# One rounding copy and one store of cross attention stand one round later

## The diff under test

In the list of rounds that all engines walk, the step "high" of table 0 goes from round 5 to round 6, ahead of "low", and the step "away" of table 0 goes from round 7 to round 8, ahead of "places" and "load_c". "low" stays in round 6.

```diff
     if r == 5:
         do("last", b - 1, 0)
-        do("high", b + 1, 0)
     if r == 6:
         do("copy_v", b - 1, 0)
+        do("high", b + 1, 0)
         do("low", b + 1, 0)
     if r == 7:
         do("weights", b - 4)
         do("total", b + 1, 1)
+    if r == 8:
         do("away", b + 1, 0)
-    if r == 8:
         do("places", b - 4)
         do("load_c", b + 2)
         do("expand", b - 1, 0)
```

## What the kernel has to compute

```python
x = x + attn(layernorm(x), ...)                      # self attention
x = x + xattn(layernorm(x), ctx, ...)                # cross attention
x = x + ffn(layernorm(x), ...)                       # experts

# xattn, of one sequence, 8 heads of 16 channels, 512 positions
q, k, v = Wq @ x + bq, Wk @ c + bk, Wv @ c + bv
q, k = q * cos + rot(q) * sin, k * cos + rot(k) * sin
out = Wo @ (softmax(q k^T / 4) v) + bo

# ffn, the choice of experts, of each token
scores = sigmoid(x @ gate_w)                         # 32 experts in 4 groups
# keep the 2 groups with the largest maxima, then the 6 largest scores in them
expert_out = sum over the 6 of weight * (silu(x @ w_gate) * (x @ w_up)) @ w_down
out = expert_out + shared expert
```

## Baseline

| what | before |
|---|---|
| time, median of 3 runs | 4170.01 us (4169.51 to 4177.16) |
| the profiled execution | 4172.9 us, span 4171.1 us |
| busy over the span: PE, DVE, ACT, POOL | 95%, 69%, 56%, 42% |
| from 1100 to 1950 us (cross attention, 850 us): PE, DVE, ACT, POOL busy | 797.37, 727.27, 604.41, 443.21 us |
| the same stretch: granted TensorE clock | 1.00 |

### One profiled run, no edit

One profiled execution on the slowest core, in us unless ns is written; L12 is line 12 of the kernel. 1 busy time (PEld: TensorE's weight loads), 2 busy tenths in 40 slices (PEclk: granted clock), 3 DMA queues, 4 the chain that ended last, 5 costly groups with the idle time before them and its releaser, 6 DMA issues.

```text
span 4171.1 us, 75277 instructions
## 1 busy us (share of the span) xinstructions
PE 3953.7 (95%) x25210; PEld 3138.4 (75%) x25210; DVE 2894.1 (69%) x6051; ACT 2350.4 (56%) x5458; POOL 1768.5 (42%) x2191
## 2 busy tenths in 40 slices
PE   6999999979999999999589999999999999999999
PEld 6888888854444444444279999999999999999998
DVE  4666666657888888888457777777777777775333
ACT  4666666647777777777335555555555555553111
POOL 1222222233555555554315555555555555553110
PEclk9999999979999999999789999999999999999999
DMA  5000000023333333333238888888888888886221
GB/s 184 17 22 23 24 22 22 22 74 105 112 113 114 114 113 113 113 114 109 82 119 251 250 253 250 256 253 250 251 249 250 261 256 250 250 248 179 91 81 61
DMA packets 289230, 617.55 MB, mean 148 GB/s; under 512 B 71585, under 2 KB 80161, under 8 KB 288849
## 3 DMA queue, kind: packets, MB, share of 16 engines
q1 hardware_dynamic: 221136, 453.83, 33.3%
q0 software_dynamic: 67136, 157.86, 15.6%
q10 hardware_dynamic: 576, 1.05, 0.1%
HBM read 461.81 MB, written 150.21 MB: 147 GB/s over the span
## 4 chain that ended last, share of the span: by engine, by line
PE 81%; DVE 7%; DMA 5%; ACT 3%; issue 2%; SPq 1%; POOL 1%; ACTq 0%; POOLq 0%; DVEq 0%
PE ps L501 16%; PE ps L503 15%; PE ps L502 15%; PE ps L536 6%; PE ps L653 5%; PE ps L488 4%; PE ps L523 3%; PE ps L616 3%; DMA XI<-x_normed,TI 3%; PE ps L636 3%; PE ps L754 3%; PE ps L579 2%; PE ps L780 2%; DVE NM L1172 2%; ACT PX L906 2%
## 5 line engine op out<-in xcount | busy, mean ns | idle before, releaser
L501 PE MATMUL ps<-WG,XT 128*128 128x352 f32 x2416 | 807.1, 334 | 20.9 <-DVE XT L1366 18.4
L503 PE MATMUL ps<-WG,XT 128*128 128x352 f32 x2416 | 780.6, 323 | 0.0
L502 PE MATMUL ps<-WG,XT 128*128 128x352 f32 x2416 | 777.5, 322 | 0.0
L906 ACT ACTIVATE PX<-ps 128x1024 f32<-128x1024 f32 x512 | 523.2, 1022 | 275.5 <-PE ps L636 267.8
L1172 DVE TENSOR_REDUCE NM<-ps 128x2 f32<-128x1024 f32 x512 | 622.5, 1218 | 70.5 <-PE ps L616 67.7
L1649 POOL DMA_INDIRECT sum<-YO,TI x238 | 397.8, 1671 | 643.9 <-issue 530.1
L1372 DVE TENSOR_TENSOR HS<-ps,HS 128x352 f32<-128x352 f32 x302 | 158.4, 524 | 556.3 <-ACT HS L1033 554.9
L1033 ACT ACTIVATE HS<-ps 128x352 f32<-128x352 f32 x302 | 140.3, 464 | 598.3 <-PE ps L503 598.3
L501 PEld LDWEIGHTS ps<-WG,XT 128*128 128x128 f32 x2416 | 456.3, 189 | 21.6 <-DVE XT L1366 18.8
L1330 DVE TENSOR_TENSOR WG<-WL,WG 128x704 fp32r<-128x704 f32 x524 | 447.9, 881 | 27.6 <-ACT WG L1007 27.6
L502 PEld LDWEIGHTS ps<-WG,XT 128*128 128x128 f32 x2416 | 458.5, 190 | 0.0
(11 more groups left out here) (259 smaller groups left out, 8574.9 us busy)
## 6 DMA issues: line engine op xcount, KB each, us to landing
WL<-in_w_gate SPq DMA_DIRECT2D x127, 704.0 KB
WL<-in_w_up SPq DMA_DIRECT2D x127, 704.0 KB
DL<-in_w_down SPq DMA_DIRECT2D x127, 512.0 KB
kq_parts<-HL SPq DMA_DIRECT2D x64, 512.0 KB, 3.0
KS<-kq_parts SPq DMA_DIRECT2D x384, 64.0 KB
QS<-kq_parts SPq DMA_DIRECT2D x384, 64.0 KB
DL<-in_w_down SPq DMA_DIRECT2D x127, 192.0 KB
CB<-sum POOLq DMA_DIRECT2D x64, 256.0 KB, 3.0
```

What stands on the lines that cost most here:

```text
L501: pe.matmul(out_, lh(0), rh(0), start=first, stop=False)
L502: pe.matmul(out_, lh(0), rh(1), start=False, stop=False)
L503: return pe.matmul(out_, lh(1), rh(0), start=False, stop=last)
L906: act.activation(PX[:, n % 4, :, :], ps[:, 5 * 512:7 * 512], ACT.Exp, scale=0.25).then_inc(S["a_px"], 1)
```

## A guess before measuring

The prediction took the cross attention path to run mostly through TensorE. From 4170 us it took off 27 x 0.77 = 20.8 us, less about one microsecond for leaks, giving 4150 us, range 4145 to 4160.

## Measured

Change in run time: -0.41%.

The changed kernel takes 4154.32 us (median of 6 runs, 4149.89 to 4160.43) against 4170.58 us of the kernel before (6 runs, 4166.72 to 4177.16). The ratio is 0.9959 with a 95% interval of 0.9946 to 0.9972: faster, by some 17 us with an interval of 12 to 23 us.

The account below looks back on a forecast made before the run.

Parts of the forecast that it names:

- The mask is held until POOL is done, and both meet in 27 blocks: Cross attention, choice of experts: VectorE's mask, 954 ns median against 181 shortest, looks held until POOL's subtraction ends; 27 blocks.
- TensorE's wait is on the path, so a block gains 0.77 us, 20.8 us in all: Cross attention: TensorE waits 0.83 us for the late rotation; the mask gives back 0.77 us, 20.8 us over 27 blocks.
- The rounding copy holds the next exponential back by 0.35 us, and that fits into the slack: ScalarE is free near 1427.5, TensorE ready near 1427.17; the 0.35 us fit into the next score's slack.
- One microsecond for what may leak: About one microsecond taken off the expected gain for what may leak from the exponential's 0.35 us delay on ScalarE.
- The way to slower: POOL's moved work holds something else on VectorE: Subtraction and second table's addition on POOL hold other VectorE operations, 0.35 us reaches TensorE in 31 blocks: 4181 us; slower 0.04.

## Afterwards

### Why the prediction was right, and where it was too large

**The cause.** In the kernel before, VectorE's small mask operation in the choice of experts took 954 ns instead of 181 in 27 of 32 blocks, because POOL's 128x512 subtraction of the first rotated table ran at the same time; the mask ended when POOL ended. The rotation behind it came late and TensorE waited 0.83 us for it in the block looked at, 20.3 us over the 24 blocks from 1105 to 1944 us. The change makes POOL's subtraction start after the mask. With the subtraction alone moved, and ScalarE in its old order, the mask was short and the kernel took 4155.98 us against 4170.92 us of before beside it. With another subtraction put beside the mask of the changed kernel, the mask took 833 ns again and the kernel 4170.56 us. The same added subtraction placed ahead of the choice cost nothing (34.28 us a block against 34.27).

**The mask is held until POOL is done, and both meet in 27 blocks.** Right. The two ends lie 0.04 us apart before the change and 0.03 us apart with the added operation. The Trainium skill's page "SBUF — State Buffer", section "Who interferes with whom", says that VectorE and GpSimd share a pair of ports as an exclusive lock, that a tensor_scalar can need that pair and a tensor_reduce doesn't on this chip, and that the one that comes first keeps it for the whole instruction. The traces here agree: the mask, a tensor_scalar that began 0.36 us after POOL's subtraction, ended with it, and all 512 reductions from PSUM in cross attention took 1.19 to 1.23 us, before and after, with POOL running beside many of them.

**TensorE's wait is on the path, so a block gains 0.77 us, 20.8 us in all.** Right in kind and too large in size. The wait went from 20.3 to 0.3 us, but a block gained 0.67 us, and the 27 blocks 18.14 us. The step that was too large is that TensorE's whole wait comes off the time. The 0.1 us is lost at the next matmul of the weighted values, which starts 0.44 us behind its score instead of 0.33. Once TensorE is early, this matmul comes up against ScalarE's copy out of its bank, which stands behind an exponential that the change doesn't make earlier: the matmul starts 0.14 us behind the copy's end, where it had 0.81 us before. With that copy one place earlier a block took 34.22 us instead of 34.27, so about half of the loss is the copy's place, and the other half isn't settled.

**The rounding copy holds the next exponential back by 0.35 us, and that fits into the slack.** Right. The exponential starts 0.71 us behind the start of its score after the change, against 0.44 us before, so it is held back by 0.27 us. With POOL's subtraction moved and ScalarE left in its old order it starts 0.45 us behind its score, and a block takes 34.28 us against 34.27: the later exponential costs nothing that can be seen.

**One microsecond for what may leak.** Too small: 20.8 became 18.1 us, a leak of 2.7 us, and not at the later exponential, for which the microsecond was set aside, but at the matmul of the values. The predicted 4150 us lies 4.3 us below the measured 4154.32 us. The leak beyond that one microsecond explains 1.7 us of them, and 0.6 us is the kernel before, which took 4170.58 us where the prediction started from 4170; the rest is less than executions of one kernel differ by (4149.89 to 4160.43 us).

**The way to slower: POOL's moved work holds something else on VectorE.** It didn't happen. In the block shown the subtraction and the addition behind it now run from 1422.16 to 1424.67. In that time VectorE does reductions from PSUM, which keep their 1.21 or 1.22 us, and a reciprocal, which keeps its 0.26 us. Over the whole span VectorE's busy time fell from 2894.1 to 2872.7 us, and these 21.4 us are about what the masks gave back (20.8 us).

### What to carry to other kernels

When a tiny VectorE operation takes several times its shortest duration in most of its calls, look at what POOL does in the same microseconds, and whether the two end together. Then move the POOL operation past it rather than make it shorter: where it stands decides, and a subtraction of this size was free when it began 2.2 us ahead of the mask or 3.3 us behind its start. Count the gain only up to the next wait that does not move along; here the engine that became early came up against a copy on a third engine 1.6 us later, and 0.1 of 0.77 us was lost again, about half of it to that copy.

### What the hardware showed that was not expected

Not every operation of VectorE on a small table is held beside POOL: with the added subtraction a match-and-replace on 128x34 elements took its 0.18 us at 1421.23, inside POOL's operation of 1420.97 to 1422.25, and the mask that followed on 128x32 took 0.83 us. And the mask isn't the only one that is held. Two more places in the trace of the kernel before:

```profile
...
888.04 1.26 POOL L1561 TENSOR_TENSOR HL<-T,HL 128x512 fp32r<-128x512 f32 x1
888.11 1.74 DVE L1142 TENSOR_TENSOR SQ<-OA,MR 128x512 f32<-128x512 f32 x1 [3.62 <-POOL MR L1526]
...
2038.76 1.27 POOL L1576 TENSOR_TENSOR OS<-on,OS 128x512 fp32r<-128x512 f32 x1 [1.45 <-ACT OS L925]
2038.84 1.21 DVE L1278 TENSOR_SCALAR SI<-S 128x8 int32<-128x8 f32 x1
...
```

The small tensor_scalar of L1278 takes 170 ns in the median and 1209 ns here, where another subtraction of POOL stands beside it; in the changed kernel its longest is 298 ns. The product of two tables in SBUF (L1142) takes 681 ns in the median and 1737 ns here, and as much in the changed kernel. So the meeting costs other operations of VectorE too. Which operations are held and which aren't, these runs don't settle.

The stages outside the 28 blocks differ from trace to trace, at one place at least with the clock that TensorE is granted. Rows of two stretches at the end of self attention, before and, below, after (the column ahead of the last two is the granted clock, 0.50 being the 1.2 GHz level and 1.00 the 2.4 GHz level):

```profile
860.00:865.00 5.00, 4.18 (x23) 3.06 (x24) 1.71 (x6) 2.67 (x15) 3.18 (x3) 0.50 0.00 0
865.00:870.00 5.00, 5.00 (x24) 4.08 (x24) 3.03 (x11) 2.90 (x16) 0.20 (x1) 0.80 0.00 0
```

```profile
860.00:865.00 5.00, 5.00 (x25) 3.68 (x26) 1.71 (x3) 1.77 (x9) 3.39 (x3) 0.50 0.00 0
865.00:870.00 5.00, 5.00 (x21) 4.09 (x20) 1.81 (x9) 2.91 (x16) 0.00 (x0) 0.61 0.00 0
```

From 865 to 870 us the engine was busy all the time in both, and the clock came back to the upper level later in the second. There the same run of matmuls ended 0.31 us later, though it had begun 0.91 us earlier. No instruction that the change moves had run by then, so these 1.2 us aren't the change's doing, and a gain is better read from a part that repeats 27 times than from two spans.
